# The output of the last normalisation moved from the second to the fourth expert of a tile on VectorE

**Profile.** One profiled execution on the slowest core, in us unless ns is written; L12 is line 12 of the kernel. 1 busy time (PEld: TensorE's weight loads), 2 busy tenths in 40 slices (PEclk: granted clock), 3 DMA queues, 4 the chain that ended last, 5 costly groups with the idle time before them and its releaser, 6 DMA issues.

```text
span 1832.7 us, 81575 instructions
## 1 busy us (share of the span) xinstructions
PE 1694.1 (92%) x35591; PEld 1403.5 (77%) x35591; DVE 1462.5 (80%) x3326; ACT 1076.9 (59%) x2352; POOL 605.3 (33%) x470
## 2 busy tenths in 40 slices
PE   6999999999999999999999999999979999999996
PEld 5788887878888878788887887887757767777674
DVE  4877888787878888787787887887858888888886
ACT  5665555655665556556565665555546656666563
POOL 3322232222222322232222322232215454554544
PEclk9999999999999999999999999999989999999998
DMA  7000000000000000000000000000012231322311
GB/s 213 4 10 9 4 9 4 9 4 9 5 8 10 4 9 4 9 4 9 9 4 9 4 9 4 9 4 9 4 59 74 95 116 58 116 79 95 116 53 64
DMA packets 38129, 60.80 MB, mean 33 GB/s; under 512 B 3080, under 2 KB 24848, under 8 KB 37776
## 3 DMA queue, kind: packets, MB, share of 16 engines
q1 hardware_dynamic: 37776, 55.59, 9.0%
HBM read 46.93 MB, written 4.46 MB: 28 GB/s over the span
## 4 chain that ended last, share of the span: by engine, by line
PE 70%; DVE 12%; issue 8%; ACT 6%; POOL 2%; DMA 1%; DVEq 0%; SPq 0%; ACTq 0%; POOLq 0%
PE bank L539 9%; PE bank L672 8%; PE bank L541 8%; PE bank L540 8%; PE bank L627 7%; PE bank L682 5%; PE bank L658 5%; PE bank L630 5%; PE bank L579 5%; PE bank L589 4%; PE bank L646 3%; PE bank L615 3%; DVE v_sb L1517 2%; DVE kt_sb L1510 2%; ACT v_sb L972 2%
## 5 line engine op out<-in xcount | busy, mean ns | idle before, releaser
L471 POOL TENSOR_TENSOR rn_sb<-ss_sb,expo 128x8 f32<-128x8 f32 x128 | 213.6, 1669 | 787.1 <-DVE ss_sb L1272 787.1
L1227 DVE TENSOR_TENSOR qq_sb<-qq_sb,tot_sb 128x512 f32<-128x512 f32 (+1 forms) x384 | 261.9, 682 | 188.6 <-PE bank L627 150.3
L1227 DVE TENSOR_TENSOR k_sb<-k_sb,tot_sb 128x512 f32<-128x512 f32 (+1 forms) x384 | 324.5, 845 | 5.8 <-PE bank L630 5.6
L997 ACT ACTIVATE at_sb<-diag_sb 32x256 f32<-32x256 f32 x256 | 106.0, 414 | 169.9 <-DVE diag_sb L1239 165.2
L972 ACT ACTIVATE v_sb<-bank,rn_sb 128x128 f32<-128x128 f32 x512 | 139.5, 383 | 83.2 <-PE bank L541 80.4
L627 PEld LDWEIGHTS bank<-qq_sb,k_sb 128*32 128x32 f32 x12288 | 128.1, 110 | 59.1 <-issue 43.8
L627 PE MATMUL bank<-qq_sb,k_sb 128*32 128x16 f32 x12288 | 148.9, 185 | 23.0 <-issue 21.6
L961 ACT ACTIVATE a_sb<-bank 128x512 f32<-128x512 f32 x128 | 76.5, 599 | 154.6 <-PE bank L541 148.3
L672 PE MATMUL bank<-v_sb,at_sb 128*128 128x128 f32 x1024 | 151.8, 292 | 4.9 <-DVE res L1279 2.9
L507 POOL TENSOR_TENSOR wq_lo<-v_sb,wq_hi 128x512 fp32r<-128x512 f32 x80 | 108.9, 1365 | 122.6 <-ACT wq_hi L1120 122.6
L507 POOL TENSOR_TENSOR wk_lo<-v_sb,wk_hi 128x512 fp32r<-128x512 f32 x80 | 110.2, 1381 | 114.5 <-ACT wk_hi L1120 114.5
(11 more groups left out here) (191 smaller groups left out, 4297.1 us busy)
## 6 DMA issues: line engine op xcount, KB each, us to landing
ew_raw<-cw_dram SPq DMA_DIRECT2D x32, 768.0 KB, 6.3
x_nat<-in_L_attn_x_dram SPq DMA_DIRECT2D x16, 256.0 KB, 3.3
x_nat<-x_all SPq DMA_DIRECT2D x16, 256.0 KB, 2.6
ew_raw<-cw_dram SPq DMA_DIRECT2D x16, 256.0 KB, 3.7
e_sb<-cw_dram SPq DMA_DIRECT2D x16, 256.0 KB, 7.0
out_dram<-k_sb SPq DMA_DIRECT2D x16, 256.0 KB, 2.3
ew_raw<-in_L_ffn_exp_w_dram SPq DMA_DIRECT2D x3, 512.0 KB, 4.7
qq_sb<-in_L_attn_Wq_dram SPq DMA_DIRECT2D x1, 512.0 KB, 3.9
```

The lines of the kernel that those rows point to most:

```text
L471: nc.gpsimd.tensor_tensor(rn_sb[par][:, i, :, :].rearrange("p h c -> p (h c)"), ss_sb[:, i * G:(i + 1) * G], expo[:, 0:G], ALU.pow).then_i ...
L1227: return nc.vector.tensor_tensor(view, view, by, ALU.mult)
```

**Timings so far.**

- time, median of 3: 1831.86 us (1828.76 to 1832.57)
- the profiled execution's own time: 1834.5 us
- its span: 1832.7 us
- PE busy: 1694.1 us (92%)
- PEld busy: 1403.5 us (77%)
- DVE busy: 1462.5 us (80%)
- ACT busy: 1076.9 us (59%)
- POOL busy: 605.3 us (33%)

**Computes.**

```python
def _moe(x, gate_w, exp_w1, exp_w3, exp_w2, sh_w1, sh_w3, sh_w2):
    scores = jax.nn.softmax(xt @ gate_w.T, axis=-1)
    topv, topi = jax.lax.top_k(scores, K)
    topv = topv / jnp.sum(topv, axis=-1, keepdims=True)
    combine = jnp.zeros((t, E), xt.dtype).at[jnp.arange(t)[:, None], topi].set(topv)
    g = _silu(jnp.einsum('td,edh->eth', xt, exp_w1))
    u = jnp.einsum('td,edh->eth', xt, exp_w3)
    yexp = jnp.einsum('eth,ehd->etd', g * u, exp_w2)
    routed = jnp.einsum('te,etd->td', combine, yexp)
    shared = _silu(xt @ sh_w1) * (xt @ sh_w3) @ sh_w2
    return (routed + shared).reshape(b, s, d)
h = x @ lin0_w + lin0_b
h = _swiglu(h, swi1_w1, swi1_b1, swi1_w2, swi1_b2)
h = _moe(h, ...)
h = h @ lin1_w + lin1_b
h = _swiglu(h, swi2_w1, swi2_b1, swi2_w2, swi2_b2)
...
x = _layernorm(x + attention(x))
x = _layernorm(x + h)
```

**Modification.**

`ln2_out(n - 2, par)` is called after the fourth expert (e == 3) instead of after the second (e == 1), and there behind `head_xt`. The operations and the order of all others stay as they are.

```diff
                         if e == 3 and has_next:
                             head_xt(n + 1, 1 - par)
-                        if e == 1 and not first:
+                        if e == 3 and not first:
                             ln2_out(n - 2, par)
                         if e == 4 and has_next:
                             logits(n + 1)
```

**After the run.** Change in run time: -0.47%.

The changed kernel takes 1821.8 us (median of 5 runs, 1821.37 to 1823.8), the kernel before 1831.2 us (median of 5): the ratio is 0.9953, 95% interval 0.9936 to 0.9970. It is 9.4 us faster.

The account below looks back on a forecast made before the run. It took a 28.6 us tile (PE busy 26.3, DVE 24.7), with PE waiting for L1448 and the chain running through the fifth expert and ACT. Gaining 1.0 us in 14 tiles took 14 us off 1831.9: 1818 us, range 1806 to 1830.

Parts of the forecast that it names:

- 1.0 us a tile: Expert stage: gain taken per tile, below PE's 1.76 us idle; over 14 tiles 14 us of 1831.9, so 1818 us.
- would end before TensorE is done with its earlier work: Before the tile's first down projection: L1448 can end near 1480.2, so PE no longer waits for it.
- the 1.76 us of TensorE's idle time: PE's one large idle stretch, before the first down projection, waiting for L1448; said to go, with only 1.0 us gained.
- the output is on the path at the new place: After the fourth expert: the output now delays the fifth expert, whose product the chain needs through ACT's table loads.
- Its time there: Output's four operations at the new place: about 2.2 us, estimated from 1.4 alone and 3.01 beside two POOL operations.
- 0.6 to 1.4 us: Per tile: how much earlier the fifth expert's work, and with it the table load at 1488.02, was to come.
- The strongest rival in the prediction: Output takes 3 us at the new place too; fifth expert 0.5 us later, 1839 us; no chance of its own, slower 0.04.

**Why the prediction was right, and where it was too high.**

The prediction said 1818 us, from 1.0 us a tile in 14 tiles; the measured time is 1821.8 us against 1831.2, and an undisturbed tile gains 0.75 us (28.62 to 27.87). The 13 steady tiles gave 7.8 us together and not 13 x 0.75, since one of them became 1.0 us longer (it waited for a transfer) and one gained 0.4 us only.

The main cause: at the old place VectorE's four operations of the output ran beside two back-to-back subtractions on GpSimd (the low parts for the experts 0 and 1; "the pair" in what follows) and took 3.01 us, and what the pair adds was on the path. With each of the pair cut to 8 of 512 columns they took 1.12 us, and a tile of the kernel before fell from 28.6 to 26.7 us (1796.3 us in all against 1825.1, ratio 0.984). After the move the pair meets the third expert's product instead, 1.57 us where it took 0.68, and there it costs 0.2 us a tile, since VectorE waits 0.74 us for ScalarE just behind when the pair is cut. The output meets a single subtraction at the new place and takes 2.06 us. The sum by tiles: 1.94 us off with the pair, 1.0 us on for the new place without the pair (27.7 against 26.7), 0.2 us on when the pair comes back: 0.75 us. So the gain is that of an accident of neighbours, and with the pair gone the same move loses: 1813.1 us against 1796.3.

Point by point:

- That L1448 (the subtraction on VectorE that frees the bank for the first down projection) would end before TensorE is done with its earlier work was right: it was put at 5.6 us after the last operation of the variance and measured at 5.63 (7.53 before). The waits of TensorE for it fell from 26.5 to 4.9 us over the stage.
- That the 1.76 us of TensorE's idle time would not all be gained was right. A tile's length is set by when the fifth expert's second product (L1517) starts on VectorE, counted from the last operation of the variance (11.69 us before, 11.31 after) and by the stretch from there to the ranking of the next tile's scores (3.32 before, 2.93 after); the rest is 13.6 us in every kernel measured. The stretch was 3.32 because ScalarE's high part of the fifth expert stood in order behind the sixth expert's Silu, which waited for TensorE. That Silu came 1.90 us earlier (12.31 to 10.41), of which the stretch could use 0.39: it is 2.93 now, and stayed 2.93 in five kernels, whatever the arrival was. So 0.39 of the gain is TensorE's and 0.38 VectorE's, and the second is worth something only with the first. In one tile of each kernel that product came 0.35 us late. In the kernel before that tile was as long as the others; in the changed kernel it was 0.36 us longer. With L1448 alone moved ahead of the output, TensorE's term came (3.32 to 2.93), while the arrival was 0.31 later and the tile all but unchanged (28.5 us, ratio 0.9981, 0.9961 to 1.0002).
- That the output is on the path at the new place was right: done twice there, the added operations moved the next product by 1.02 us and the tile grew by 1.0 us. Its time there was put at 2.2 us, from 1.4 alone and 3.01 beside the pair. It is 2.06, and 1.11 alone.
- The step that was mis-sized is "1.0 us a tile", a figure taken from the middle of 0.6 to 1.4 us and not summed from the pieces. The pieces of VectorE's way to the fifth expert are, from the two timelines: 0.51 us of wait for rstd and 3.01 us of output off; 2.06 us of output on at the new place; the third expert's first product 0.89 longer and 0.64 of wait ahead of it; the fourth expert's 0.74 shorter; the low part of the head (L1443) 0.28 longer. The sum is 0.39 us off. With TensorE's 0.39 it is 0.78, not 1.0.
- Not in the prediction at all: the third expert's product comes earlier, and in some tiles it is now the transfer of the combine weights that it waits for. That wait rose from 7.1 us in 2 tiles to 16.1 us in 9 (5.2 and 5.7 us of it in the first tile). The transfer stands close behind ScalarE's Silu: where the product waited for the Silu it waited 0.46 us, in a tile close by 0.64 us for the transfer. Mostly that costs nothing, since a product that starts later meets less of the pair: wait and product together took 2.2 us each time (0.46 and 1.76, 0.64 and 1.57, 1.35 and 0.87). It cost in one steady tile, where the wait was 2.19 us and the tile 29.6.
- The end of the kernel isn't in the prediction either. The last tile gave back 3.5 us: TensorE's idle stretch for L1448 was 3.17 us there, and the clock after it 0.72 of full over 6 us; after the change it is 1.28 us and the clock stays at 1.00. The stretch behind the last tile took 1.3 us of that back: TensorE's wait there is the same (2.06 and 2.04 us), but behind it the clock stayed at 1.00 in the kernel before and was 0.52 in the changed one. Why it fell there stays open.

The strongest rival in the prediction, that the output takes its 3 us at the new place as well (1839 us), did not come: one subtraction stands beside it, not two, and it takes 2.06 us.

On the mechanism the Trainium skill, SBUF — State Buffer, section "Who interferes with whom", says that VectorE and GpSimd share a pair of ports, and that with a VectorE operation in a two-port mode, which a tensor-by-scalar operation can enter, whoever comes second "fully blocks". It says that a VectorE operation with two SBUF inputs contends with GpSimd's reads, and that outside these modes one with at most one SBUF input does not. The trace agrees: operations of the output that take 0.34 us took up to 1.33 us, about one whole subtraction of 1.30 us; products with both inputs in SBUF took 0.68 us alone and up to 1.78 us beside the pair; and products with one input in PSUM (L1517) took 0.69 us everywhere.

**What to carry to other kernels.**

Before moving an operation, look at what the other engine that slows it does at the old and at the new place, and price the operation beside each neighbour; then look at what is pushed into the gap that it leaves, and whether a wait behind that hides the price. Idle time of the busiest engine is only worth what the next in-order engine can use: here 0.39 of 1.76 us, with VectorE's way as it was. Sum the pieces to the instruction that ends the tile, and look for the wait that stood just behind the old one, here a transfer 0.2 us behind.

**What the runs showed of the hardware.**

TensorE's granted clock fell after some waits and not after others, and the length of the wait alone doesn't say which. An idle stretch of 1.76 us in each tile left it at 1.00 (kernel before). With L1448 behind the fourth expert's products the stretch was 2.29 us, and the clock was 0.59 over 4 us soon after it (between the levels of 1.2 and 2.4 GHz, most of it at the lower), with passes of 128x512 coming 0.43 us apart instead of 0.23; the kernel took 1856.1 us, where the kernel before took 1825.1. The last tile of the kernel before, behind a stretch of 3.17 us, shows the same: TensorE's timeline, then busy time by stretch.

```profile
1798.31 0.47 PE L539 MATMUL bank<-wk_hi,ew_hi 128*128 128x512 f32 x1 [3.17 <-DVE wvo_lo L1448]
```

```profile
1797.00:1803.00 6.00, 4.69 (x14) 3.74 (x15) 3.83 (x6) 1.75 (x3) 2.85 (x2) 0.72 0.16 48
```

One wait stands in both kernels with nearly the same length, behind the last tile, where L1448 belongs to the tail. TensorE's timeline in the kernel before:

```profile
1821.25 0.47 PE L539 MATMUL bank<-wvo_hi,swf_hi 128*128 128x512 f32 x1 [2.06 <-DVE wvo_lo L1448]
1821.56 0.39 PE L540 MATMUL bank<-wvo_lo,swf_hi 128*128 128x512 f32 x1
```

and in the changed kernel:

```profile
1809.26 0.76 PE L539 MATMUL bank<-wvo_hi,swf_hi 128*128 128x512 f32 x1 [2.04 <-DVE wvo_lo L1448]
1809.82 0.63 PE L540 MATMUL bank<-wvo_lo,swf_hi 128*128 128x512 f32 x1
```

Before, the granted clock is 1.00 in the 3.3 us behind it, and the passes come 0.23 us apart; after, it is 0.52 (nearly all of it at the lower level, 1.2 GHz) and they come 0.43 us apart. The six passes and the wait behind them take 4.46 us instead of 3.20. So the changed kernel lost one fall of the clock, in the last tile, and got another behind it; why the clock fell after the one wait and not after the other stays open.

What a collision costs depends on what meets. Beside the output's small operations the pair on GpSimd took 2.56 us, no more than two subtractions of 1.30 us, so all of the delay was VectorE's. Beside the third expert's long product the pair took 3.00 us, and both engines lost.
